# FFN gate and up matmuls and the causal mask in 64-row tiles, transposes at the end of slot 1

**Profile.** The page is one execution under the profiler, slowest core; times in us unless marked ns, Lnnn a source line. Parts: engine busy times, 40 slices in busy tenths (PEclk is TensorE's granted clock), DMA queues, the critical chain, the costliest instruction groups (busy, mean ns, idle before and its releaser), DMA issues.

```text
span 1033.3 us, 18038 instructions
## 1 busy us (share of the span) xinstructions
PE 926.3 (90%) x5768; PEld 500.0 (48%) x5768; DVE 650.9 (63%) x999; ACT 458.9 (44%) x1007; POOL 259.1 (25%) x293
## 2 busy tenths in 40 slices
PE   0877999899998999999999899899999999999996
PEld 0643353444547445463637436353546636353535
DVE  7875766566666676657565685657565765657324
ACT  0401635455451544545452364545454264635371
POOL 6200125212122125212212313312212321122233
PEclk9975999999999899999999899999999999999998
DMA  7342111130202302031211402122111212120001
GB/s 199 112 132 83 32 53 37 32 114 17 89 17 74 99 17 88 16 114 32 73 31 34 135 21 73 31 65 80 39 56 34 92 31 73 32 73 1 2 1 41
DMA packets 41634, 61.42 MB, mean 59 GB/s; under 512 B 10177, under 2 KB 26433, under 8 KB 39490
## 3 DMA queue, kind: packets, MB, share of 16 engines
q1 hardware_dynamic: 41538, 60.20, 19.3%
HBM read 38.68 MB, written 20.97 MB: 58 GB/s over the span
## 4 chain that ended last, share of the span: by engine, by line
PE 63%; DVE 21%; issue 9%; POOL 3%; DMA 2%; SPq 1%; ACT 1%; DVEq 1%; POOLq 0%; ACTq 0%
DVE mx L942 14%; PE bank L718 12%; PE bank L682 12%; PE mb L651 9%; PE bank L694 9%; PE st L752 8%; PE mb L657 5%; PE mb L622 4%; PE bank L811 2%; POOL xin L391 1%; DVE gated L997 1%; SPq L298 1%; DVE o_rows L962 1%; DVE gated L992 1%; DMA qk_parts<-qks 1%
## 5 line engine op out<-in xcount | busy, mean ns | idle before, releaser
L533 ACT ACTIVATE prob<-st 128x512 f32<-128x512 f32 (+3 forms) x768 | 335.7, 492 | 414.7 <-PE st L752 412.1
L942 DVE TENSOR_REDUCE mx<-mb 128x2 f32<-128x768 f32 (+2 forms) x372 | 354.8, 954 | 211.0 <-PE mb L657 145.1
L418 POOL TENSOR_SCALAR_AFFINE_SELECT prob<-prob 128x512 f32<-128x512 f32 x128 | 81.6, 637 | 539.1 <-ACT prob L533 539.0
L651 PE MATMUL mb<-ks,qs 48*128 48x384 f32 (+2 forms) x744 | 154.1, 411 | 42.9 <-DVE mx L942 39.8
L752 PE MATMUL st<-qs,ks 50*128 50x512 f32 (+3 forms) x768 | 171.7, 443 | 4.8 <-DMA qs<-ct 4.4
L752 PEld LDWEIGHTS st<-qs,ks 50*128 50x128 f32 x768 | 72.2, 185 | 191.8 <-issue 96.6
L682 PE MATMUL bank<-prob,vals 128*32 128x512 f32 (+3 forms) x1536 | 163.6, 498 | 0.8 <-POOL prob L418 0.8
L385 POOL TENSOR_TENSOR hid<-gated,hid 128x512 fp32r<-128x512 f32 x64 | 83.7, 1307 | 137.4 <-ACT hid L499 137.4
L651 PEld LDWEIGHTS mb<-ks,qs 48*128 48x128 f32 x744 | 72.2, 191 | 93.1 <-DVE mx L942 86.7
L694 PE MATMUL bank<-wd,hid 128*128 128x256 f32 x768 | 98.1, 289 | 2.7 <-POOL hid L385 2.7
L694 PEld LDWEIGHTS bank<-wd,hid 128*128 128x128 f32 x768 | 97.3, 197 | 4.7 <-issue 3.4
(11 more groups left out here) (129 smaller groups left out, 766.8 us busy)
## 6 DMA issues: line engine op xcount, KB each, us to landing
qk_parts<-qks SPq DMA_DIRECT2D x16, 1024.0 KB, 4.7
qs<-qk_parts SPq DMA_DIRECT2D x192, 64.0 KB, 2.3
ks<-qk_parts SPq DMA_DIRECT2D x192, 64.0 KB, 2.3
xin<-in_L_attn_x SPq DMA_DIRECT2D x8, 1024.0 KB, 6.5
out_y<-xin SPq DMA_DIRECT2D x16, 256.0 KB, 2.2
prob<-in_L_ffn_gate_w SPq DMA_DIRECT2D x1, 1024.0 KB, 7.4
prob<-in_L_ffn_up_w SPq DMA_DIRECT2D x1, 1024.0 KB, 9.8
gacc<-in_L_ffn_down_w SPq DMA_DIRECT2D x1, 1024.0 KB, 4.8
```

The costliest lines, as they stand in the source:

```text
L418: nc.gpsimd.affine_select(out=own, in_=own, compare_op=ALU.is_ge, fill=0.0, base=0, pattern=[[0, GH], [1, P]], channel_multiplier=-1).then ...
L533: nc.scalar.activation(prob[:, k % PR, h, 0:n], bank[BANK_ST + i % NST][:, 0:n], ACT.Exp).then_inc(exp_done, 1)
L651: mm = nc.tensor.matmul(dst[:, r, 0:n], qs[par][at:at + KROWS, pair, i * P:(i + 1) * P], ks[par][at:at + KROWS, pair, c * CH:c * CH + n], ...
L942: nc.vector.tensor_reduce(mx[:, c, :, pair, i], mx_banks(m, first)[:, :, 0:n], AX.X, ALU.max).then_inc(mx_read, 1)
```

**Timings so far.**

| What | Before |
|---|---|
| Time, median of 3 runs | 1039.99 us (1039.79 to 1040.03) |
| Profiled execution, own time / span | 1034.84 us / 1033.3 us |
| TensorE matmul busy | 926.3 us (90%), 5768 matmuls |
| TensorE weight loads busy | 500.0 us (48%) |
| VectorE / ScalarE / GpSimd busy | 650.9 / 458.9 / 259.1 us |
| Gate and up matmuls (L718) | 768 in four groups, mean 438 to 458 ns |
| Mask matmuls (L657) | 496, mean 229 ns |
| Granted TensorE clock | 0.968 of full speed |
| Chain that ended last | TensorE 63%, VectorE 21%, issue 9% |

**Computes.**

```python
xn = _layernorm(x, axis=-1)
s = _L0_attn_ref(xn, ...)      # causal softmax attention with RoPE over the heads, then w_proj
g = _silu(_L0_ffn_ref(xn, ...))
return x + s * g
...
# inside _L0_ffn_ref
g = jnp.einsum('bsh,ih->bsi', hidden_state, Wg)
u = jnp.einsum('bsh,ih->bsi', hidden_state, Wu)
h = jax.nn.silu(g) * u
return jnp.einsum('bsi,hi->bsh', h, Wd)
```

**Modification.** Gate and up contract in half-height tiles: row half 0 works on phase `ph` (gate or up of one unit) while row half 1 does the other half of the contraction of phase `ph - 1`, in the other bank. A slot has nine phases, each over two positions, three pairs of matmuls at each. The mask is added by two half-height matmuls per row half, of 128 and 64 columns, from constants `sel` and `causal` that are copied to the other row half at the start. In slot 1 all four transposes of the next batch's rows come at the slot's end, and the projection's chunks there follow the two halves of the down matmuls. In other slots both chunks come behind `pe_ct`, which uses another bank. The tanh and the two gating products move by one or two positions.

```diff
-GATED = 2 * KT * len(SPLIT_TERMS)
-
-GATED_AT = [[i] for i in range(3)] + [[3, 4], [5, 6]] + [[i + 2] for i in range(5, NPOS - 2)] + [[], []]
+FTERMS = KT * len(SPLIT_TERMS)
+PHASES = 2 * UNITS + 1
+PHASE_AT = (0, 2, 5, 8, 11, 14, 17, 20, 22)
+FFN_AT = [[(ph, f) for ph in range(PHASES) for f in range(FTERMS) if PHASE_AT[ph] + f // 3 == p] for p in range(NPOS // 2)]
...
-P_BANKS = (BANK_MX, BANK_MX + 1)
+P_BANKS = (BANK_X, BANK_MX)
+LT_END = (BANK_X, BANK_G, BANK_U, BANK_MX)
...
             load_x(sp, 0)
+            sp.wait_ge(consts, N_CONSTS)
+            for tile in (sel, causal):
+                sp.dma_start(tile[ROWG:P, :, :], tile[0:ROWG, :, :]).then_inc(mask_in, 16)
...
             if diag:
-                for r in range(2):
-                    mm = nc.tensor.matmul(dst[:, r, n - P:n], identb[:, :], causal[:, :], start=False, stop=True,
-                                          skip_group_check=True)
+                for half in range(2):
+                    for r in range(2):
+                        at = r * ROWG
+                        mm = nc.tensor.matmul(dst[:, r, n - P + half * ROWG:n], sel[at:at + ROWG, half, :], causal[at:at + ROWG, half, half * ROWG:P],
+                                              start=False, stop=half == 1, skip_group_check=True)
...
+        def pe_half(s, ph, f, r):
+            unit, w, dst = ph // 2, (wg, wu)[ph % 2], (bank[BANK_G], bank[BANK_U])[ph % 2]
+            kt, (x_part, w_part) = f // len(SPLIT_TERMS), SPLIT_TERMS[f % len(SPLIT_TERMS)]
+            own, t = slice(r * ROWG, (r + 1) * ROWG), UNITS * (s % 2) + unit
+            rows = xnT[own, x_part, kt, 0:CH] if s < 2 else xnF[own, x_part, kt, :]
+            return nc.tensor.matmul(dst[:, :], w[own, w_part, kt, t * P:(t + 1) * P], rows, start=(r == 0 and f == 0),
+                                    stop=(r == 1 and f == FTERMS - 1), skip_group_check=True)
...
-        def pe_gated(pe, b, s, unit, f, last):
+        def pe_gated(pe, b, s, ph, f):
             g = SLOTS * b + s
...
+            if ph < 2 * UNITS:
+                if f == 0:
+                    if ph >= 2:
+                        pe.wait_ge((g_read, h_done)[ph % 2], count(UNITS * g + ph // 2 + FREE))
...
+                mm = pe_half(s, ph, f, 0)
+                if f == FTERMS - 1:
+                    mm.then_inc(half_done, 1)
+            if ph:
+                if f == 0:
+                    pe.wait_ge(half_done, count(2 * UNITS * g + ph))
+                mm = pe_half(s, ph - 1, f, 1)
+                if f == FTERMS - 1:
+                    mm.then_inc((g_done, u_done)[(ph - 1) % 2], 1)
...
-                    if s == 1 and not last and k in LT_STEPS:
...
-                        pe_lt(pe, b + 1, u, BANK_U)
...
-                        for n_f in GATED_AT[2 * p] + GATED_AT[2 * p + 1]:
-                            pe_gated(pe, b, s, n_f // GATED, n_f % GATED, last)
+                        for ph, f in FFN_AT[p]:
+                            pe_gated(pe, b, s, ph, f)
...
-                if more:
+                if s == 1 and not last:
+                    pe.wait_ge(xn_done, count(NJ * (b + 2)))
                     pe.wait_ge(mx_read, count(NMX * (g + 2)))
-                    pe_p(pe, (s + 3) % SLOTS, order[0], P_BANKS[0])
-                if s == 1 and not last:
-                    pe_lt(pe, b + 1, 2, BANK_X)
-                    pe.wait_ge(g_read, count(UNITS * (g + 1) + FREE))
-                    pe_lt(pe, b + 1, 3, BANK_G)
+                    pe_lt(pe, b + 1, 0, LT_END[0])
                 if not (last and s == SLOTS - 1):
-                    pe.wait_ge(h_done, count(UNITS * (g + 1) + FREE))
                     pe_ct(pe, g + 1)
                 pe_pv(pe, b, s, NSTEP - 1)
                 if s == 1 and not last:
-                    pe.wait_ge(lt_read, count(4 * (b + 2)))
-                if more:
+                    pe.wait_ge(g_read, count(UNITS * (g + 1) + FREE))
+                    pe_lt(pe, b + 1, 1, LT_END[1])
+                    pe.wait_ge(h_done, count(UNITS * (g + 1) + FREE))
+                    pe_lt(pe, b + 1, 2, LT_END[2])
+                    pe.wait_ge(ct_read, count(g + 2))
+                    pe_lt(pe, b + 1, 3, LT_END[3])
+                elif more:
+                    pe_p(pe, (s + 3) % SLOTS, order[0], P_BANKS[0])
+                    pe.wait_ge(ct_read, count(g + 2))
                     pe_p(pe, (s + 3) % SLOTS, order[1], P_BANKS[1])
...
-                        if k % 3 == 1 and h == 1:
+                        if k % 3 == 2 and h == 0:      (tanh on ScalarE)
...
-                        if k % 3 == 1 and h == 3:      (first gating product on VectorE)
-                        if k % 3 == 2 and h == 2:      (second)
+                        if k % 3 == 2 and h == 1:
+                            dve_half(dve, g, k // 3)
+                        if k % 3 == 0 and k and h == 3:
+                            dve_hid(dve, g, s, k // 3 - 1)
```

More of the change, by code:

```diff
@@ L33 @@
 LT_UNITS = [(half, k) for half in (1, 0) for k in range(KT)]
-LT_STEPS = (6, 9)
 BLK = 32
@@ L46 @@
 SPLIT_TERMS = ((0, 0), (0, 1), (1, 0))
-GATED = 2 * KT * len(SPLIT_TERMS)
-GATED_AT = [[i] for i in range(3)] + [[3, 4], [5, 6]] + [[i + 2] for i in range(5, NPOS - 2)] + [[], []]
-assert sum(GATED_AT, []) == list(range(UNITS * GATED))
+FTERMS = KT * len(SPLIT_TERMS)
+PHASES = 2 * UNITS + 1
+PHASE_AT = (0, 2, 5, 8, 11, 14, 17, 20, 22)
+FFN_AT = [[(ph, f) for ph in range(PHASES) for f in range(FTERMS) if PHASE_AT[ph] + f // 3 == p] for p in range(NPOS // 2)]
+assert sum(map(len, FFN_AT)) == PHASES * FTERMS
 PR = 2
@@ L124, in build @@
         ident = sb("ident", [P, P])
-        identb = sb("identb", [P, P], BF16)
         one = sb("one", [1, 2])
-        causal = sb("causal", [P, P], BF16)
+        causal = sb("causal", [P, 2, P], BF16)
+        sel = sb("sel", [P, 2, P], BF16)
         wv = sb("wv", [P, 2, KT, E], F32R)
@@ L214, in build @@
         k_ones = sem("k_ones")
+        mask_in = sem("mask_in")
+        half_done = sem("half_done")
         wd_scaled = sem("wd_scaled")
@@ L278, in build @@
         FREE = 1
+        N_CONSTS = 3
         block = ctx.enter_context(nc.Block())
@@ L419, in pool_batch @@
                                                 pattern=[[0, GH], [1, P]], channel_multiplier=-1).then_inc(mask_done, 1)
-                    if s == 1 and not last and 1 <= k < 5:
-                        for t in range(2 * k - 2, 2 * k):
+                    if s == 1 and not last and 4 <= k < 8:
+                        for t in range(2 * k - 8, 2 * k - 6):
                             pool_row(pool, b + 1, t)
@@ L424, in pool_batch @@
                         pool_norm(pool, b, s - 1, 1)
-                    if k % 3 == 0 and k:
+                    if k % 3 == 1 and k > 1:
                         pool_hid(pool, g, k // 3 - 1)
@@ L432, in pool_batch @@
                 pool_y(pool, b, u)
-        N_CONSTS = 2
         ROPE_SOURCES = ((wa[:, 0, :], P), (wa[:, 1, :], P), (ba, 1))
@@ L439, in _ @@
             nc.gpsimd.memset(ident[:, :], 0.0).then_inc(pool_step, 1)
-            nc.gpsimd.memset(causal[:, :], 0.0).then_inc(pool_step, 1)
+            nc.gpsimd.memset(sel[0:ROWG, :, :], 0.0).then_inc(pool_step, 1)
+            nc.gpsimd.memset(causal[0:ROWG, :, :], 0.0).then_inc(pool_step, 1)
             nc.gpsimd.memset(one[:, :], 1.0).then_inc(consts, 1)
-            pool.wait_ge(pool_step, 2)
+            pool.wait_ge(pool_step, 3)
+            nc.gpsimd.affine_select(out=sel[0:ROWG, :, :], in_=sel[0:ROWG, :, :], compare_op=ALU.not_equal, fill=1.0,
+                                    base=0, pattern=[[-ROWG, 2], [1, P]], channel_multiplier=-1).then_inc(consts, 1)
+            nc.gpsimd.affine_select(out=causal[0:ROWG, :, :], in_=causal[0:ROWG, :, :], compare_op=ALU.is_ge, fill=LOWEST,
+                                    base=0, pattern=[[ROWG, 2], [-1, P]], channel_multiplier=1).then_inc(consts, 1)
             nc.gpsimd.affine_select(out=ident[:, :], in_=ident[:, :], compare_op=ALU.not_equal, fill=1.0,
                                     base=0, pattern=[[-1, P]], channel_multiplier=1).then_inc(pool_step, 1)
[L445 to L448, removed]
             pool.wait_ge(rope_in, 16 * 4)
@@ L503, in act_ct @@
             act.wait_ge(ct_in, count(16 * 2 * CPARTS * g))
-            nc.scalar.activation(ct[:, :], bank[BANK_U][0:CPARTS * GH * NJ, 0:P], ACT.Copy).then_inc(ct_read, 1)
+            nc.scalar.activation(ct[:, :], bank[BANK_MX][0:CPARTS * GH * NJ, 0:P], ACT.Copy).then_inc(ct_read, 1)
         def acc(c, m):
@@ L533, in act_batch @@
                         nc.scalar.activation(prob[:, k % PR, h, 0:n], bank[BANK_ST + i % NST][:, 0:n], ACT.Exp).then_inc(exp_done, 1)
-                        if k % 3 == 1 and h == 1:
+                        if k % 3 == 2 and h == 0:
                             n_u = UNITS * g + k // 3
@@ L538, in act_batch @@
                             act.wait_ge(g_read, count(n_u + FREE))
```

(87 more changed lines are left out.)

**Outcome.** Slower: a run takes 2.9% more time than it did.

The change made the kernel slower: 1069.22 us (1064.76 to 1072.62) against 1039.89 us for the kernel before measured beside it, a ratio of 1.0294 with a 95% interval of 1.0239 to 1.0348. The profiled execution took 1072.62 us, its span is 1070.7 us. It is the slowest of four and the profiled execution of the kernel before one of its fastest, so the two spans lie 37.4 us apart where the medians lie 29.3 us apart.

The account below looks back on a forecast made before the run. Limits were taken to alternate between VectorE's row-maximum reduction and TensorE's own stream. Terms -25 + 5 + 8 + 3 - 4 = -13 us, with a little more from shorter reduction loops, gave 1024 us, 8 in 10 between 996 and 1046.

Parts of the forecast that it names:

- No term for the clock: TensorE's stream over the whole kernel: the forecast's sum lists no cost for a lower granted clock.
- The same columns in pairs of halves, three pairs in 0.81 us: FFN gate and up: three half-height pairs take 0.81 us, so 0.54 us per position instead of 0.67 us.
- Half of the 50 us that this saves reaches the end, 25 us: FFN stream over 384 positions: 50 us saved, half covered by waits for VectorE's row-maximum reduction, so 25 us counted.
- Four mask matmuls for two, 5 us: At 248 diagonal positions: two more mask matmuls, perhaps 0.03 us each, 5 us added, counting hidden ones.
- The projection behind the transpose of the maxima exposes 0.7 us in 12 slots, 8 us: Slot ends: the projection no longer fills time before the transpose; 0.7 us more exposed in some 12 slots, 8 us added.
- later last phase and constants 3 us: Later last up phase, and constants copied at the kernel's start: together 3 us added.
- transposes give 4 us: Slot 1: transposes taken out of its middle give 4 us back.
- The strongest way to the other side: FFN: pairs cost 0.33 us each like scores, no gain, added 12 us remain, about 1052 us; no separate chance given.

**Why the prediction was wrong.**

The forecast was 1024 us (996 to 1046), a gain of 13 to 16 us; the kernel took 1069.22 us against 1039.89 us, a ratio of 1.0294. Two steps failed: the sum had no term for TensorE's clock, which cost 31 us, and the gain of 25 us that it counted for the shorter FFN stream did not reach the end.

**The main cause is TensorE's clock.** The change moved the FFN's gate and up matmuls from about two at every position (a slot has 24, each with two heads' scores) to three at two positions of three. At three positions of each slot TensorE then has only its score and maximum pairs and waits for ScalarE and VectorE. Behind such a position 16 stretches begin in which its granted clock is 1.2 GHz instead of 2.4; in all there are 27 such stretches, 106.4 us from the first slot on, where the kernel before had 6 with 30.7 us and none behind these positions. With two matmuls whose result is not used put into each of these three waits per slot, the kernel went from 1069.22 to 1048.06 us, and no stretch begins there any more. With four more such matmuls in a wait at the start of a batch's third slot it took 1038.00 us, 0.9997 (0.9982 to 1.0011) of before, with 5 stretches and 24.9 us. So 108 unused matmuls gave back 31 us. The waits themselves are not what they saved: at full clock it is 2.34 us from the start of the first of these positions to the next FFN matmul and 2.75 us at the other two (medians over the slots), with the unused matmuls as without.

What the clock costs shows without any edit too: over four executions of the changed kernel the span goes from 1070.7 us at a mean granted clock of 0.931 to 1062.7 us at 0.940. That is 8.0 us for some 20 us less at the lower level (an estimate from clock and span), 0.4 us for each. Between the profiled executions without and with the 108 matmuls it is 34.7 us of span for 81.5 us, 0.43 us for each.

**It is the order, not the height of the tiles.** With full-height FFN matmuls at the same positions the kernel took 1099.82 us, again with 27 stretches; with full-height matmuls spread evenly, and all else changed, 1062.85 us and 10 stretches.

The Trainium skill, "TensorE: Matmul & The Clock Gate", section "A second HAM failure mode: psum-queue depth-cycling", tells of a kernel whose clock swings between the two levels because the engine idles briefly and often between groups of matmuls. The changed kernel's trace agrees, though its waits are for ScalarE and VectorE: the fall at 423.8 us follows waits of 0.43 and 0.41 us.

Step by step, as the prediction had it:

- *No term for the clock.* Missing, and 31 of the 45 us between forecast and measurement. The stretch was planned at full clock throughout; the question whether a shortened stream with uneven gaps keeps it was not asked.
- *The same columns in pairs of halves, three pairs in 0.81 us.* Right. They take 0.80 us from the first half to the next score pair, and the halves of a row group start 0.23 us apart behind the first.
- *Half of the 50 us that this saves reaches the end, 25 us.* Wrong. This is the other 14 us: with the clock held up by the unused matmuls the kernel takes 1038.00 us and not 1024. In slot 7 (of 0 to 15), at full clock before and after, TensorE's busy time fell by 1.88 us (64.61 to 62.73), which over 16 such slots would be 30 us (an estimate), and its idle time rose by 3.18 us. The scores now wait for the exponentials (18.9 us, 48 times; no such row before), because no FFN matmuls fill the time until the first of them is done: all 48 stand right behind the three positions without, and with the FFN spread evenly the row is gone, though the tanh keeps its new place on ScalarE. The FFN waits for both gating products (8.8 and 5.0 us). So TensorE's stream does not set the time there: six unused matmuls more in slot 7 left it at 67.9 us, 68.2 us without them. With the clock held up, the slots from first score to last are 10.2 us shorter in all (704.3 to 694.1 us), but 9.7 us of FFN halves now come behind the last score, where the ends count them. And 9.0 of the 10.2 us are in the three slots out of whose middle the transposes went.
- *Four mask matmuls for two, 5 us.* Nothing of it shows: the FFN starts 0.10 us behind the first mask matmul, as it did.
- *The projection behind the transpose of the maxima exposes 0.7 us in 12 slots, 8 us; later last phase and constants 3 us; transposes give 4 us.* Net +7 us; the ends of the slots grew by 17.8 us, by 12.7 us with the clock held up, of which 9.7 us are the FFN halves that moved there and 3.0 us the rest. The wait of that transpose grew from 6.1 to 7.6 us only, because the late FFN halves stand in it: with the FFN full-height and spread as before it was 16.2 us. With the gaps filled and the projection put ahead again, this wait shrank by 5.6 us, but the time hardly moved (1048.06 to 1046.50 us); the down matmuls then waited 2.5 us more for the last unit's hidden values.
- *The strongest way to the other side: pairs do not overlap and cost 0.33 us each, 1052 us.* Not what happened; the pairs overlap, and the time ended on that side for another reason.

What stays open: what the other 3.0 us at the ends are, the later hidden values or the transposes at the end of slot 1, and whether half-height tiles spread evenly would gain anything, for no such kernel was built. The Trainium skill, "TensorEngine Tiling (Array Packing)", section "Key Properties", says that changing the tiling mode drains TensorE. The runs fit this as far as they go: two full-height matmuls between half-height ones took 0.67 us, and back to back they would take 0.48 us; the drain was not measured alone.

**What to carry to other kernels.**

A shorter TensorE stream is worth nothing where another engine's chain then ends last, and it can cost more than it saved: here the clock dropped to 1.2 GHz behind short waits bunched in one place, and every microsecond there cost about 0.4 us. Spread the work that fills the time evenly between the waits, and after a change of order read the granted clock before anything else. To find out what a clock fall costs, put matmuls whose result is not used into the wait: if the time goes down although work was added, and the granted clock goes up while the stretch with the wait stays as long, it was the clock.

**What was not expected of the hardware.**

- The clock fell although TensorE did not stand still for long: before the fall at 423.8 us its longest single wait was 0.43 us.
- Two half-height halves of different phases in two banks streamed 512 columns every 0.23 us, next to the 0.24 us per 512 columns of back-to-back full-height matmuls (0.12 us per 256). Splitting the contraction cost nothing in this stream, though the weight loads of gate and up doubled from 768 to 1536 (all weight loads busy 500.0 us before, 565.0 us after).
- 108 added full-height matmuls made the kernel 31 us faster.
